# Expert weights issued from other blocks, and queries and first keys loaded inside the block that splits the keys

### What does this kernel compute?

```python
def _L2_xattn_ref(...):            # 16 heads of 16; L0, L1, L3 are of the same form
    q = queries @ Wq + bq          # 256 rows
    k = keys @ Wk + bk             # 4096 rows
    v = values @ Wv + bv
    out = softmax(q k^T * SCALE) v @ Wo + bo    # L3: softmax over the 32 largest scores
def _L1_ffn_ref(...):              # 8 experts of 896, top two, gated
    y = einsum(silu(x w1) * (x w3) * g, w2)
def _L2_ffn_ref(...):              # 8 experts of 1024, each takes its 64 best rows
def _L3_ffn_ref(...):              # 8 experts of 1024, top two
```

### Which lines change?

- `layer_norm` before the experts of layers 1 and 3 issues only the first expert's weights; the other two, and the next layer's small weights, are issued at the start of the experts' block.
- The six experts of layer 2 are issued in `attend` of the self-attention, not in its layer norm.
- In all four cross attentions the queries are read back inside the block that splits, once their parts have landed, by SyncE and not ScalarE; the block now ends after they are in.
- In layers 2 and 3 that block also reads the first five (four) heads' keys, one head after each stored item from the tenth key item on, and GpSimd sets the ones there. All 16 late values are then spread over the first scores of the attention block.

```diff
-def layer_norm(core, *starting):
+def layer_norm(core, *starting, later=False):
...
-                if core.ahead is not None:
+                if core.ahead is not None and not later:
                     core.ahead.loading.issue(sp)
...
-def attend(core, oT, q, k, v, heads, width, mask=None):
+def attend(core, oT, q, k, v, heads, width, mask=None, start_loads=None):
...
+            if start_loads is not None:
+                block.sync(start_loads)
...
-        layer_norm(core, loading, core.early[1])
+        layer_norm(core, loading)
...
+        def experts_in(sp):
+            core.early[1].issue(sp)
+            core.early[1].issue_rest(sp)
...
     def issue(self, sp):
-        for e in range(self.buffers):
+        self.fetch(sp, 0)
+
+    def issue_rest(self, sp):
+        for e in range(1, self.buffers):
             self.fetch(sp, e)
...
             def _(sp):
+                weights.issue_rest(sp)
+                if core.ahead is not None:
+                    core.ahead.loading.issue(sp)
                 for e in range(BUF, E):
...
-        layer_norm(core, weights)
+        layer_norm(core, weights, later=True)
...
+class Keys:
...
+    def fetch(self, sp):
+        h = self.fetched
+        stack_keys(sp, self.of(h), self.kd, h, self.landed[h % self.ring])
+        self.fetched += 1
...
-                values.ones(pool)
+                chain = Chain(pool, core.counter("pool_chain"))
+                chain(values.ones(pool))
+                keys.ones(nc.gpsimd, rows)
...
             def _(sp):
+                landed = lambda i: stored[i % RING].reached(16 * PARTS * (i // RING + 1))
+                half = DT + (len(items) - DT) // DT
                 for i, (_, store, j, width, _) in enumerate(items):
                     sp.wait_ge(*rest.reached(i + 1))
                     for k in range(PARTS):
                         sp.dma_start(store(k, j), part[:, k, i % RING, 0:width]).then_inc(*stored[i % RING].step(16))
+                    if i == DT + 1:
+                        for q in range(DT):
+                            sp.wait_ge(*landed(q))
+                        queries.fetch(sp)
+                    if i == half + 1:
+                        for k in range(half - RING, half):
+                            sp.wait_ge(*landed(k))
+                    if i > half and keys.fetched < keys.ring:
+                        keys.fetch(sp)
                 for c in stored:
                     sp.wait_ge(c.sem, c.count)
+                sp.wait_ge(*queries.all_in())
...
-    waiting, rest = values.early + WAITING, LATE - WAITING
+    here = keys.fetched > 0
+    waiting = values.early + (0 if here else WAITING)
+    rest = ST - waiting
...
-                pe.wait_ge(*queries_in.reached(16 * SLOTS))
...
-                stack_queries(act, qs, qd, queries_in)
...
+                    if i == 2 * DT - 1:
+                        for q in range(DT):
+                            sp.wait_ge(*stored[q].reached(16 * PARTS))
+                        queries.fetch(sp)
```

More of the change, by code:

```diff
@@ L516, in layer2_attention @@
         loading.wait()
-        attend(core, oT, lambda h: q[:, h, :], lambda h: k[:, h // 2, :], v, H, HW, mask=mask)
+        def experts_in(sp):
+            core.early[1].issue(sp)
+            core.early[1].issue_rest(sp)
+        attend(core, oT, lambda h: q[:, h, :], lambda h: k[:, h // 2, :], v, H, HW, mask=mask, start_loads=experts_in)
         dense_rows(core, core.x, oT, wo, DT, D, bias=bo, residual=core.x)
@@ L934, in layer2_ffn @@
     nc = core.nc
-    begun = core.early is not None
-    memory, weights = core.early or layer2_experts(core)
+    memory, weights = core.early
     core.early = None
@@ L943, in layer2_ffn @@
         hot, gated = sb("hot", [P, TT, E, TAKE]), sb("gated", [P, TT, E, TAKE])
-        layer_norm(core, *([] if begun else [weights]))
+        layer_norm(core)
         dense_rows(core, s, core.xnT, w["gate"], DT, E)
@@ L1393, with __init__, of, arrived @@
 STACK_DMAS = 3
+class Keys:
+    def __init__(self, core, ks, kd, ring):
+        self.ks, self.kd, self.ring, self.fetched = ks, kd, ring, 0
+        self.landed = [core.counter(f"stack_in{i}") for i in range(ring)]
+        self.since = [c.count for c in self.landed]
+    def fetch(self, sp):
+        h = self.fetched
+        stack_keys(sp, self.of(h), self.kd, h, self.landed[h % self.ring])
+        self.fetched += 1
+    def of(self, h):
+        return self.ks[:, h % self.ring, :]
+    def arrived(self, h):
+        return self.landed[h % self.ring].reached(16 * STACK_DMAS * (h // self.ring + 1), since=self.since[h % self.ring])
+    def ones(self, pool, rows):
+        return pool.memset(self.ks[STACK:STACK + rows, :, :], 1.0)
+class Queries:
+    def __init__(self, core, qd, copies):
+        self.qd, self.copies, self.landed = qd, copies, core.counter("queries_in")
+    def fetch(self, sp):
+        for qs in self.copies:
+            stack_queries(sp, qs, self.qd, self.landed)
+    def all_in(self):
+        return self.landed.sem, self.landed.count
 def start_context(core, sp, src):
@@ L1403, in start_context, with split_columns @@
     core.context_in = landed.sem, landed.count
-def split_columns(core, jobs, values):
+def split_columns(core, jobs, values, queries, keys, rows):
     nc = core.nc
@@ L1491 @@
 LATE = 16
+RING = 5
+LARGEST_RING = 4
 class Values:
@@ L1520, in ones @@
         for cut in ones_of(self.vp):
-            self.core.nc.gpsimd.memset(cut, 1.0)
+            last = self.core.nc.gpsimd.memset(cut, 1.0)
+        return last
     def share(self, i, n):
@@ L1531, in stack_queries, with exponentials @@
         eng.dma_start(qs[i * HD:(i + 1) * HD, :, :], qd[Q_PART[i]]).then_inc(*landed.step(16))
-def exponentials(core, oT, qs, qd, kd, values, scale):
+def exponentials(core, oT, qs, keys, values, scale):
     nc = core.nc
@@ L1543, in exponentials @@
     STEPS = NH * GROUPS
-    RING = 5
     AFTER = 4
     LEAD = PER_HEAD + AFTER + 2
-    stack_in = [core.counter(f"stack_in{i}") for i in range(RING)]
     shifted, weighed, mixed, scored, topped, best, parted, turned, placed, out_, ones_in = (core.counter(x) for x in (
         "shifted", "weighed", "mixed", "scored", "topped", "best", "parted", "turned", "placed", "put", "ones_in"))
-    queries_in = core.counter("queries_in")
-    waiting, rest = values.early + WAITING, LATE - WAITING
+    here = keys.fetched > 0
+    waiting = values.early + (0 if here else WAITING)
+    rest = ST - waiting
     with core.scratch() as sb:
-        ks = sb("ks", [STACK + ROWS_M, RING, S], BF16)
         pT = sb("pT", [P, 2, QUAD * T])
@@ L1560, in _ @@
             def _(sp):
-                for h in range(NH):
-                    if h == 1:
-                        sp.wait_ge(*queries_in.reached(16 * SLOTS))
+                for h in range(keys.fetched, NH):
                     if h >= RING:
                         sp.wait_ge(*shifted.reached((h - RING + 1) * GROUPS))
-                    stack_keys(sp, ks[:, h % RING, :], kd, h, stack_in[h % RING])
+                    keys.fetch(sp)
             @block.tensor
@@ L1572, in rows @@
                     if r % PER_HEAD == 0:
-                        pe.wait_ge(*stack_in[h % RING].reached(16 * STACK_DMAS * (h // RING + 1)))
+                        pe.wait_ge(*keys.arrived(h))
                     if r >= 2:
@@ L1576, in rows @@
                     nc.tensor.matmul(core.bank[4 + r % 2], qs[0:STACK, h, t * P:(t + 1) * P],
-                                     ks[0:STACK, h % RING, c * BANK:(c + 1) * BANK], start=True, stop=True).then_inc(*scored.step())
+                                     keys.of(h)[0:STACK, c * BANK:(c + 1) * BANK], start=True, stop=True).then_inc(*scored.step())
                 def turn(h):
@@ L1590, in shift @@
                     if i == 0:
-                        pe.wait_ge(*ones_in.reached(1))
+                        if not here:
+                            pe.wait_ge(*ones_in.reached(1))
                         pe.wait_ge(*values.kept.reached(ST, since=values.since[1]))
@@ L1599, in shift @@
                         last = nc.tensor.matmul(core.bank[2 * (i % 2) + u // 2][:, (u % 2) * T:(u % 2 + 1) * T],
-                                                ks[:, h % RING, k * P:(k + 1) * P], qs[:, h, :], start=True, stop=True)
+                                                keys.of(h)[:, k * P:(k + 1) * P], qs[:, h, :], start=True, stop=True)
                     last.then_inc(*shifted.step())
@@ L1657, in _ @@
                 chain = Chain(pool, core.counter("pool_chain"))
-                nc.gpsimd.memset(ks[STACK:STACK + ROWS_M, :, :], 1.0).then_inc(*ones_in.step())
-                pool.wait_ge(*ones_in.reached(1))
+                if not here:
+                    keys.ones(nc.gpsimd, ROWS_M).then_inc(*ones_in.step())
+                    pool.wait_ge(*ones_in.reached(1))
                 for h in range(NH):
@@ L1770, in cross, with biased_heads @@
```

(70 more changed lines are left out.)

### Where does the old version spend its time?

The page is one execution under the profiler, slowest core; times in us unless marked ns, Lnnn a source line. Parts: engine busy times, 40 slices in busy tenths (PEclk is TensorE's granted clock), DMA queues, the critical chain, the costliest instruction groups (busy, mean ns, idle before and its releaser), DMA issues. The chain is left out here.

```text
span 2253.9 us, 32704 instructions
## 1 busy us (share of the span) xinstructions
PE 1799.3 (80%) x11884; PEld 1057.6 (47%) x11884; DVE 1324.1 (59%) x3420; ACT 1005.4 (45%) x1539; POOL 265.9 (12%) x506
## 2 busy tenths in 40 slices
PE   4559998947499995399989998457689999956499
PEld 3444443536344444378754443224344444424288
DVE  4958884649478863222248885142478888727400
ACT  1436664505456661011245665121347777734232
POOL 2640000003500000000021000000212122200000
PEclk9879998769789995599999999578899999967599
DMA  4163220010533201414254220603621222000332
GB/s 126 55 142 61 60 43 20 1 36 29 131 74 69 57 1 47 166 50 152 70 143 92 61 57 1 229 19 108 147 57 30 43 43 43 1 3 1 113 112 80
DMA packets 97652, 156.38 MB, mean 69 GB/s; under 512 B 19669, under 2 KB 80937, under 8 KB 90860
## 3 DMA queue, kind: packets, MB, share of 16 engines
q1 hardware_dynamic: 96523, 150.28, 24.9%
q10 hardware_dynamic: 960, 3.93, 1.2%
HBM read 127.18 MB, written 27.00 MB: 68 GB/s over the span
## 5 line engine op out<-in xcount | busy, mean ns | idle before, releaser
L2353 DVE MAX8 I-17053cand<-psum 128x8 f32<-128x128 f32 x1024 | 232.4, 287 | 64.7 <-PE psum L2185 60.9
L1674 DVE TENSOR_REDUCE I-6512pm<-psum 128x1 f32<-128x512 f32 x256 | 172.6, 690 | 53.0 <-PE psum L1576 49.5
L1674 DVE TENSOR_REDUCE I-1128pm<-psum 128x1 f32<-128x512 f32 x256 | 172.3, 690 | 46.5 <-PE psum L1576 43.4
L1674 DVE TENSOR_REDUCE I-12258pm<-psum 128x1 f32<-128x512 f32 x256 | 172.2, 690 | 42.0 <-PE psum L1576 39.0
L1509 PE MATMUL psum<-area,ctxT 128*128 128x256 f32 x512 | 146.4, 424 | 36.2 <-PEq L98 35.2
L2269 ACT ACTIVATE I-17051penalty<-psum 128x1024 bf16<-128x1024 f32 x128 | 131.0, 1023 | 72.0 <-PE psum L2206 71.3
L1649 ACT ACTIVATE I-1126pT<-psum 128x1024 f32<-128x1024 f32 x128 | 130.9, 1023 | 62.7 <-PE psum L1599 62.2
L1649 ACT ACTIVATE I-6510pT<-psum 128x1024 f32<-128x1024 f32 x128 | 130.9, 1023 | 62.7 <-PE psum L1599 62.2
L1649 ACT ACTIVATE I-12256pT<-psum 128x1024 f32<-128x1024 f32 x128 | 130.9, 1023 | 62.7 <-PE psum L1599 62.2
L1509 PEld LDWEIGHTS psum<-area,ctxT 128*128 128x128 f32 x512 | 110.4, 218 | 69.7 <-issue 51.5
L2276 ACT ACTIVATE I-17052p<-psum 128x1024 f32<-128x1024 f32 x128 | 130.4, 1019 | 2.2 <-PE psum L2223 1.9
(11 more groups left out here) (649 smaller groups left out, 3320.4 us busy)
## 6 DMA issues: line engine op xcount, KB each, us to landing
I-15649up_w<-in_L_ffn_w SPq DMA_DIRECT2D x8, 1024.0 KB, 12.3
I-15650down_w<-in_L_ffn_w SPq DMA_DIRECT2D x8, 1024.0 KB, 12.1
I-30026up_w<-in_L_ffn_w SPq DMA_DIRECT2D x8, 1024.0 KB, 4.9
I-30027down_w<-in_L_ffn_w SPq DMA_DIRECT2D x8, 1024.0 KB, 7.5
I-10719up_w<-in_L_ffn_w1T SPq DMA_DIRECT2D x8, 896.0 KB, 4.8
I-10720gated_w<-in_L_ffn_w3T SPq DMA_DIRECT2D x8, 896.0 KB, 7.6
I-10721down_w<-in_L_ffn_w2T SPq DMA_DIRECT2D x8, 896.0 KB, 9.5
key_parts<-I-264part SPq DMA_DIRECT2D x48, 128.0 KB
```

Source lines behind the costliest of these rows:

```text
L1674: nc.vector.tensor_reduce(pm[:, h % 2, t, c:c + 1], core.bank[4 + r % 2], AX.X, ALU.max).then_inc(*topped.step())
L2353: last = nc.vector.max(ranks[:, c * IN_TILE + u, :], sets[:, u])
```

### What were the times without the change?

| what | us |
|---|---|
| time, median of 3 (lowest, highest) | 2254.4 (2252.29, 2259.97) |
| the profiled execution: time, span | 2255.71, 2253.9 |
| TensorE busy, VectorE busy, ScalarE busy | 1799.3, 1324.1, 1005.4 |
| norm ahead of the experts of layer 1: first and last DMA issue | 926.30, 948.24 |
| norm of layer 2's self-attention: its start, its first and last weight issue | 1415.75, 1416.21, 1439.26 |
| layer 2's `attend`: ScalarE's first and last instruction start | 1458.54, 1470.27 |
| norm ahead of the experts of layer 3: first and last weight issue | 2114.40, 2121.51 |
| layer 2's cross attention: split stores begin, attention block begins | 1120.13, 1169.66 |
| layer 3's cross attention: split stores begin, attention block begins | 1568.50, 1617.05 |
| in layer 2's cross attention: SyncE waits for the queries | 10.8 |

### Faster or slower?

Faster: a run takes 0.89% less time than it did.

The kernel takes 2234.94 us (median of 4; 2233.63 to 2238.78) against 2255.11 us before (median of 4). The ratio is 0.9911, with a 95% interval from 0.9889 to 0.9933: faster by 20 us, where about 51 were forecast. The profiled execution took 2236.04 us, its span 2234.2 us.

What follows compares the result with a forecast made beforehand. Where the change acts, blocks wait for SyncE to get DMAs accepted or first scores wait for loads, not for arithmetic. Gains of 18 + 13 + 3.5 + 11 + 2 + 4, about 51 us of 2254.4, give 2203 us, range 2190 to 2216.

Steps and rivals of the forecast that it cites:

- net gain: Layer 2's cross attention: 5 us gained as ten value products move among the scores, less a longer split: 2 us net.
- with queries, keys and ones present, about 15 us go: Layer 3's cross attention: the wait for the first value copy shrinks by about 15 us; net 11 after a longer split.
- I estimate a split 4 us longer: Layer 3's split: SyncE issues query loads and four heads' keys between stores, sharing their queue; costs 4 us.
- The norms: Norms before layer 1's experts, layer 2's self-attention and layer 3's experts: less waiting for loads; 18, 26 and 3.5 us removed.
- The expert layer of layer 1: Norm before layer 1's experts would end near 930.7, with fewer loads to issue: 18 us gained.
- layer 2's self-attention: Norm loses 26 us of waiting for its loads, `attend` stretches by about 12.5 us: net 13 us gained.
- the last expert layer: Layer 3's last norm drops from 8 us to some 4.5: 3.5 us gained.
- Layer 0's cross attention: Its scores start 2 us earlier.
- Layer 1's: Layer 1's cross attention: its scores start 2 us earlier.
- The forecast's way to slower: Full shared queue: both splits grow 20 us or more, `attend` 30, later experts' weights late; about 2265 us; chance of slower 0.02.

### Why was the prediction wrong?

The main cause: the blocks of layers 2 and 3 that split the keys, with the norm ahead of them, grew from 58.0 and 57.1 us to 84.8 and 83.7 us, 53 us in all, where the prediction had allowed 4 us in layer 3 and, by its net gain, 3 in layer 2. That took back most of what the change gains elsewhere. Two things made them grow: GpSimd's memset by 10 to 13 us in each, and the early key loads by 12 to 16 us.

- **The memset blocks VectorE's first cast; it was not in the sum at all.** The prediction took it that "with queries, keys and ones present, about 15 us go" in layer 3's attention block, as if setting the ones early were free. It asked only what TensorE waits for, and not what GpSimd's work runs beside in its new place. The memset takes 17.16 us in layer 2 and 13.75 us in layer 3, and VectorE's first cast from fp32 to bf16 stood for 15.30 and 11.89 us until it ended. With the memset alone moved out of the split the casts took 0.29 us, the splits fell to 72.1 and 74.0 us, and the kernel to 2214.0 us. The Trainium skill, "SBUF — State Buffer", section "Who interferes with whom", says that VectorE and GpSimd share a pair of ports to SBUF, the engines' working memory, which one instruction holds for its whole length, that a cast can need it, and that a `tensor_tensor` with two SBUF inputs is stopped only by GpSimd work that reads SBUF. This case's trace agrees: beside the memset, which only writes, the subtraction took its usual 0.43 us and the cast 15.30.
- **The key loads crowd the queue; the term was there and mis-sized.** "I estimate a split 4 us longer" was meant for the loads of queries and keys that share SyncE's queue with the stores. With the key loads alone moved out the splits fell by 15.5 and 12.3 us, and the kernel to 2219.9 us. With the memset out as well, so that only the query loads were left, the splits were 0.1 and 4.0 us longer than before the change. From the first key load on the DMA engines were 97% busy, and layer 2's block then ended with 19 us of stores and no arithmetic (5.6 without the keys). The prediction spoke of issues, and not of the bytes that stand in front of the last stores, for which the block has to wait. The keys of a head are 768 KB; at the 236 and 248 GB/s moved in these stretches of layers 2 and 3, I estimate 16.7 us for five heads and 12.7 for four. Measured were 14.0 to 15.5 and 12.3 to 12.9 us.

What the early keys and queries give back was forecast well: the attention block of layer 3 lost 14.8 us (404.3 to 389.5; forecast 15), that of layer 2 lost 6.5 us (forecast 5). Of these the keys give 7 to 9 us in layer 3 and 5 to 6 in layer 2 (there together with the place of ten value products, which was changed with them), less than the 12 to 16 us that they cost in the split. So reading keys early is a net loss here even without the memset: with both moved out the kernel took 2205.3 us, with the memset alone out 2214.0. That 2205.3 is close to the 2203 us forecast is luck: it leaves out the early keys that the forecast counted on, and has a gain in layer 1 that the forecast did not have.

The norms were right in mechanism and size. The expert layer of layer 1 gained 19.2 us (forecast 18), layer 2's self-attention 12.8 us (13: its norm lost the loads and 26.8 us of waiting, and its attention block was stretched by 11.6 us, forecast 12.5; the slower projection behind it was not foreseen), the last expert layer 3.1 us (3.5).

Layer 0's cross attention gained 2.0 us as forecast; in three further kernels, with the memset, the key loads or both moved out of the split and the same program in layers 0 and 1, it gained 3.6 to 5.8 us, so the agreement is partly luck. Layer 1's gained 10.8 us (6.4 to 10.0 in these three) where 2 were forecast. In its attention block TensorE's granted clock was 0.94 before the change, 0.99 after it, and 0.97 to 0.99 in the three, and the same 1944 matmul records were busy for 237.6 and 227.9 us. TensorE's timeline (the first line) and a stretch behind it (the second; its last three numbers are granted clock, DMA share and GB/s), of before and then of after, show where this begins:

```profile
615.79 0.87 PE L1576 MATMUL psum<-I-6509ks,I-6508qs 96*128 96x512 bf16 x2 [2.63 <-DMA I-6508qs<-query_parts]
615.80:632.80 17.00, 15.32 (x33) 6.91 (x33) 10.34 (x16) 1.49 (x4) 4.16 (x1) 0.51 0.96 185
```

```profile
610.90 0.60 PE L1639 MATMUL psum<-I-6519ks,I-5707qs 96*128 96x512 bf16 x2
610.90:627.70 16.80, 12.16 (x49) 6.20 (x48) 14.26 (x24) 2.69 (x8) 7.60 (x5) 1.00 0.70 124
```

Before the change TensorE stood idle for 2.63 us ahead of the first scores, until the queries had landed, and for the next 17 us its granted clock was 0.51 where it is 1.00 now. The first product behind the leading scores started 34.9 us after the block's start; now it is 27.1 us, and 27.0 to 28.6 in the three others, where TensorE does not wait there and the clock does not fall either. In layer 0 a wait of 1.90 us was followed by 8 us at 0.79 before the change, and neither is there after it. So 7.8 of the 10.8 us lie in this stretch; the forecast counted the wait alone. That the wait made the clock fall is what this order suggests; it was not tested by itself. The other 3 us lie at the block's end, where the clock was 0.50 for the last 6.6 us before the change. The kernel with the memset and the key loads moved out shows 0.50 there too, so that part need not come from the change.

The forecast's way to slower, key loads and stores that fill the shared queue (2265 us), named one of the two mechanisms; by itself, with the memset out, it left the kernel faster than before, at 2214.0 us.

### What carries over to other kernels?

Before work is moved to an idle engine in an earlier block, read what runs beside it there: a memset that cost next to nothing in one block held up a cast, and all stores behind it, in another. And where loads are put among stores that a block must see landed, count the bytes in front of the last store, not only the issues: a load that arrives early is worth its wait, here 5 to 9 us, and costs its place in the queue, here 12 to 16. Loads that hold up a block's end only because they are issued in a short one are best moved to a longer block, and what they cost there can be read from how long the queue took to accept them. And look at TensorE's granted clock behind its idle stretches: here it was at its lower level behind the wait for the queries and behind the stretched attention block.

### What did the runs show of the hardware?

- A GpSimd memset of bf16 on three or four partitions took 17.16 us for 20480 elements in each and 13.75 us for 16384: 0.84 ns for each element of a partition, on three partitions as on four.
- Beside it a VectorE cast of 128x256 from fp32 to bf16 in SBUF, 0.29 us by itself, lasted 15.30 us, and a subtraction with two SBUF inputs 0.43 us as ever. Maxima that VectorE takes from PSUM were not disturbed (0.69 us each): with the memset in layer 2's attention block or out of it, that block took 239.4 and 239.6 us.
- A queue with 1 MB loads accepted the first four within 2.6 us before and 3.3 us after, and the other eight in pairs at 5.1 to 5.9 us a pair: twelve took 24.7 us to issue before and 25.2 us after, in whichever block.
